# Attention and mixture of experts in one kernel: port neighbours moved apart, weight pieces moved to the seam, tile counts read earlier

## What was changed

Five edits, all of order; no instruction of work is added or removed.

```diff
-            def scatter(i):
+            def scatter(i, *tiles):
...
-                for o in range(2):
+                for o in tiles or range(2):
...
             for i in range(1, NPR):
                 if i >= 2:
                     inverse_roots_x2(i - 2)
+                if i >= 3:
+                    scatter(i - 3, 0)
+                if i >= 2:
+
+                    pool.wait_ge(xn2_ready, i - 1)
                 if i + 1 < NPR:
                     low_context(i + 1)
                 if i >= 3:
-                    scatter(i - 3)
+                    scatter(i - 3, 1)
...
-            mix(AHEAD, 0)
             pool.wait_ge(list_ready, 7)
             settle(pool)
             n, places = tiles_used(pool), last_places(pool)
+            mix(AHEAD, 0)
...
             def load(t, u):
-                if isinstance(t, int) and t == AHEAD + 2:
-                    act.wait_ge(list_ready, 3)
...
                 evacuate_x(t + 1)
+                if known(t):
+                    act.wait_ge(list_ready, 7)
+                    count.extend((tiles_used(act), last_places(act)))
+                evacuate_y(t - 1, (u - 1) % 4)
                 load(t + 2, (u + 2) % 4)
-                evacuate_y(t - 1, (u - 1) % 4)
                 high_g(t)
...
             mix(AHEAD, 0)
-            act.wait_ge(list_ready, 7)
-            n, places = tiles_used(act), last_places(act)
+            n, places = count
...
             low_channels(kT_lo, kT_hi, bank[4], bk_s, kT_ready, kT_lo_ready, 1)
+            normalise(2)
             for i in range(1, NPR):
...
-                if i + 1 < NPR:
+                if 1 < i < NPR - 1:
                     normalise(i + 1)
...
                 if i >= 6:
-                    low_piece(1, 3 * i - 18)
+                    low_piece(1, 2 * i - 12)
...
                 if i >= 6:
-                    low_piece(1, 3 * i - 17)
+                    low_piece(1, 2 * i - 11)
                 attend(i - 1)
                 if i >= 2:
                     maxima(i - 2)
-                if i >= 6:
-                    low_piece(1, 3 * i - 16)
...
                 if i + 1 == NPR:
                     residual(i - 1)
+                    low_piece(1, 4)
...
             rank_slots(NPR - 3)
             statistics2(NPR - 2)
             slots(NPR - 3)
+            low_piece(1, 5)
             normalise2(NPR - 2)
```

More of the change, by code:

```diff
@@ L1075, in high_g @@
                     nc.scalar.copy(g_hi[:, k:end, :].rearrange("p k n -> p (k n)"), b[:, 0:(end - k) * P]).then_inc(g_hi_ready, 1)
+            count = []
             def mix(t, u):
```

## What the kernel has to compute

```python
q, k, v = heads(layernorm(x), Wq, bq), heads(ctx, Wk, bk), heads(ctx, Wv, bv)      # 16 heads of 16
q_prime = relu(einsum('bhnd,fd->bhnf', q, Wqf))                                     # 64 features
k_prime = relu(einsum('bhnd,fd->bhnf', k, Wkf)) * mask
kv = einsum('bhnf,bhne->bhfe', k_prime, v)
out = einsum('bhmf,bhfe->bhme', q_prime, kv) / (q_prime . sum(k_prime) + 1e-8)
x = x + out @ Wo.T + bo
# second block: 8 experts, the best two of each token, width 896
probs = softmax(layernorm(x) @ gate_w); topk_w, topk_idx = top_k(probs, 2); topk_w /= sum(topk_w)
rows sorted by expert: h = silu(rows @ w1[e]) * (rows @ w3[e]); y = h @ w2[e]
x = x + sum over the two experts of topk_w * y
```

## Where the time went without the edit

| | |
|---|---|
| median of 3 runs | 469.48 us (468.16 to 470.0) |
| the profiled execution | 470.5 us, of which its span is 468.7 us |
| PE busy | 430.1 us, 92% of the span |
| ACT, DVE, POOL busy | 228.3, 216.8, 208.5 us |
| mean granted clock of TensorE | 0.982 of full speed |

### One profiled run, no edit

One profiled execution on the slowest core, in us unless ns is written; L12 is line 12 of the kernel. 1 busy time (PEld: TensorE's weight loads), 2 busy tenths in 40 slices (PEclk: granted clock), 3 DMA queues, 4 the chain that ended last, 5 costly groups with the idle time before them and its releaser, 6 DMA issues.

```text
span 468.7 us, 12203 instructions
## 1 busy us (share of the span) xinstructions
PE 430.1 (92%) x3921; PEld 396.5 (85%) x3922; DVE 216.8 (46%) x582; ACT 228.3 (49%) x477; POOL 208.5 (44%) x209
## 2 busy tenths in 40 slices
PE   3889899999989999889999999799999999999970
PEld 2779788888878888779999999699999999999970
DVE  4457888768976785232332331232432333333320
ACT  3667677678765533556233641552363373323320
POOL 4424084655444551497621491473258168121211
PEclk9999999999999999999999999899999999999995
DMA  8734021271146238418452128117211212121121
GB/s 253 193 129 156 24 91 58 82 283 56 39 144 240 69 125 221 130 24 269 144 151 35 34 34 261 23 34 255 37 34 30 40 23 34 34 34 30 31 36 11
DMA packets 34523, 46.10 MB, mean 98 GB/s; under 512 B 3488, under 2 KB 29344, under 8 KB 34464
## 3 DMA queue, kind: packets, MB, share of 16 engines
q1 hardware_dynamic: 22304, 31.82, 20.3%
q0 software_dynamic: 6576, 8.82, 10.9%
q10 hardware_dynamic: 5584, 4.76, 3.6%
HBM read 32.63 MB, written 12.76 MB: 97 GB/s over the span
## 4 chain that ended last, share of the span: by engine, by line
PE 69%; DVE 9%; DMA 6%; issue 5%; POOL 5%; ACT 3%; ACTq 1%; POOLq 1%; DVEq 0%
PE bank L809 29%; PE twin L828 15%; DMA out_rows<-qf,x_all 5%; PE bank L847 4%; PE twin L662 3%; PE bank L542 3%; POOL w_lo L481 2%; PE bank L544 2%; PE bank L543 2%; PE bank L588 2%; DVE w_lo L1222 2%; DVE raw L1146 2%; PE bank L605 2%; PE twin L674 2%; PE twin L787 1%
## 5 line engine op out<-in xcount | busy, mean ns | idle before, releaser
L491 POOL DMA_INDIRECT out_rows<-qf,x_all x35 | 54.6, 1560 | 149.8 <-ACT qf L1051 143.4
L809 PE MATMUL bank<-w_hi,c_hi 128*128 (+1 forms) x280 | 106.1, 379 | 2.7 <-POOL w_lo L481 1.5
L809 PE MATMUL bank<-w_lo,c_hi 128*128 (+1 forms) x280 | 103.1, 368 | 0.0
L828 PE MATMUL twin<-w_hi,kv_halves 128*128 (+1 forms) x490 | 96.1, 288 | 3.2 <-DVE kv_halves L1328 2.4
L1322 DVE TENSOR_TENSOR x_all<-bank,x_all 128x448 f32<-128x448 f32 x70 | 43.4, 623 | 115.6 <-ACT x_all L1070 115.5
L1070 ACT ACTIVATE x_all<-bank 128x448 f32<-128x448 f32 x70 | 37.8, 543 | 93.4 <-PE bank L809 87.8
L828 PEld LDWEIGHTS twin<-w_hi,kv_halves 128*128 128x128 f32 x490 | 78.3, 190 | 4.1 <-DVE kv_halves L1328 2.7
L481 POOL TENSOR_TENSOR w_lo<-raw,w_hi x18 | 76.0, 4419 | 12.2 <-ACT w_hi L1063 12.2
L809 PE MATMUL bank<-w_hi,c_lo 128*128 (+1 forms) x280 | 80.2, 368 | 0.0
L1328 DVE TENSOR_TENSOR kv_halves<-bank,kv_halves 128x512 fp32r<-128x512 f32 x66 | 38.6, 624 | 75.2 <-ACT kv_halves L1075 75.2
L828 PE MATMUL twin<-w_lo,kv_halves 128*128 (+1 forms) x245 | 69.1, 282 | 0.0
(11 more groups left out here) (219 smaller groups left out, 708.7 us busy)
## 6 DMA issues: line engine op xcount, KB each, us to landing
raw<-in_w SPq DMA_DIRECT2D x24, 896.0 KB, 7.4
x_all<-bucket ACTq DMA_DIRECT2D x31, 129.0 KB, 2.1
raw<-in_ctxT SPq DMA_DIRECT2D x8, 256.0 KB, 3.5
out_rows<-x_all SPq DMA_DIRECT2D x8, 256.0 KB, 2.1
bucket<-pad_rows SPq DMA_DIRECT2D x13, 129.0 KB, 2.6
x_all<-in_x SPq DMA_DIRECT2D x2, 512.0 KB, 6.8
x_all<-bucket SPq DMA_DIRECT2D x6, 129.0 KB, 2.3
x_all<-in_x SPq DMA_DIRECT2D x1, 768.0 KB, 6.7
```

Source lines behind the costliest of these rows:

```text
L491: pool.indirect_dma_start(out=out, out_offset=bass.IndirectOffsetOnAxis(ap=x_in[:, v, D:D + 1].bitcast(U32), axis=0), in_=y[:, v, :], in_o ...
L809: last = nc.tensor.matmul(bank[b][:, 0:MC], stationary[:, k, :], w[:, bass.ds(at + (of + k * M + c * MC), MC)], start=(k == 0 and part == ...
L828: last = nc.tensor.matmul(bank[6][:, 0:D], stationary[:, k, :], w[:, bass.ds(at + (2 * W13 + k * D), D)], start=(k == 0 and part == 0 and ...
```

## Timing with the edit

Change in run time: -1.2%.

The changed kernel takes 465.44 us, the median of 17 runs (462.83 to 471.11), and the kernel before 470.47 beside it (17 runs, 468.16 to 474.67): a ratio of 0.9883, 95% interval 0.9861 to 0.9905, or 5.5 us. The ratio leaves out the executions in a slower state of the chip (three of the 17 of the changed kernel), the medians do not. The profiled execution spans 463.0 us in place of 468.7, 5.7 less, where the sum of the prediction was 5.65. The median itself lies 1.6 above the forecast of 463.8, of which 1.0 is the median of before (470.47 here, 469.48 at the forecast); it is inside the range, and 0.4 above the forecast's own bracket of 462.5 to 465. The sum holds, but not by its own terms.

The account below looks back on a forecast made before the run. PE is busy for 92% of the span, so only its waits can be won. Attention -4.65, then -1.4, -0.1, +0.4 and +0.1 sum to -5.65: 470.5 to 464.85 profiled, 463.8 from the median; range 460.9 to 466.8.

Parts of the forecast that it names:

- (a): Step 1: normalising step 2's rows ahead of the loop lets PE start L631 earlier; gain 1.1, bounds 0.4 and 1.1.
- (b), step 2: Low context behind normalise2 frees L1195, so the low half of the queries comes earlier; gain 1.0, bounds 0.1 and 1.6.
- If a piece loses 1.28 there: Step 2: a second weight piece slowed beside L402 or the bias addition makes the attention result late for PE's L698.
- (b), steps 3 and 4: Low context behind normalise2 there: DVE's chain wins 1.0, gives back 0 to 1.3; gain 0.4 each, bounds 0 and 0.8.
- Rival 2: Steps 2 to 4: collisions move, pieces lose 1.3, attention result late; gain 3.9 or 3.5, 465.6 to 466.0; chance 0.15.
- (b), step 5: Low context behind normalise2 in step 5, which has no weight piece; gain 0.3.
- some 2.6: Attention steps: waits added to POOL hold back low_context by this many us (two scatters of 1.0 to 1.3), costed at nothing.
- (c): Weight pieces moved out of steps 6 and 7 into the seam: gains 0.65 and 1.0, seam costs 0.2, bounds 0 and 0.6.
- (d): Tile counts read earlier on ACT, so tile 5's weight halves start earlier; gain 1.4, bounds 0.6 and 2.6.
- (e): Mixture, load behind evacuate_y: nothing in plain tiles, -0.1 at second round, +0.4 at third, +0.1 at the end.
- rival 4: Mixture: a load costing over 1.78 ahead of high_g delays the silu in about 30 tiles; slower, 473; chance 0.03.
- The prediction's own sign: Mixture from tile 8 on: if longer by more than 1 us, (e) was costed wrongly.

Follow-up runs that it names:

- rows_back: Changed kernel with the rows of step 2 normalised inside step 1 again; ratio 0.9896 to the kernel before.
- low_context_back: Changed kernel with POOL's low context straight behind the inverse roots again, no wait, four scatters behind it; ratio 0.9933 to the kernel before.
- piece_moved: Changed kernel with DVE's second weight piece of steps 3 and 4 moved behind the maxima; ratio 0.9805 to the kernel before.
- low_context_last: Changed kernel with all four scatters ahead of POOL's low context from step 3 on; ratio 0.9900 to the kernel before.
- pieces_back: Changed kernel with three weight pieces in step 6 and three in step 7 again, none in the seam; ratio 0.9912 to the kernel before.
- counts_back: Changed kernel with ACT's reading of the counts back behind high_g of tile 4; ratio 0.9926 to the kernel before.
- both_load_first: Changed kernel with second piece of steps 3 and 4 and seam's sixth piece behind the maxima, load ahead of evacuate_y again; ratio 0.9805, median 461.23 us.

## Looking back

### Why the prediction was right, point by point

- **(a)** 1.1 forecast, 1.17 measured, by the mechanism named; DVE's two instructions take 0.73 at 24.20. rows_back shows it alone.
- **(b), step 2**: 1.0 forecast, 1.58 measured. The step "If a piece loses 1.28 there" went the other way: POOL paid (2.05), and POOL had time; the second piece lost 0.3 (1.38).
- **(b), steps 3 and 4**: 0.4 each forecast, but 0.04 and 0.17 lost. This step failed. Rival 2 was right for these two places: the second piece lost 1.3, and the attention result, without slack at L703, was late by all of it. low_context_back and piece_moved show both halves. The forecast went between the bounds where the row it rested on, the 2.36 of the earlier trace rows, already showed a whole piece paying.
- **(b), step 5**: 0.3 forecast, 0.35 measured. The wait added to POOL cost nothing, as forecast, but it held the low context back more than the "some 2.6" of the prediction: in step 3 it ends 5.93 behind the start of the step and not 1.54, 4.4 later, with some 1.8 to spare (low_context_last).
- **(c)**: step 6 0.65 forecast, 0.49 measured: 0.68 for the piece (low_context_back) less 0.19 for the collision that (b) brings in. But with (c) undone and (b) in place the step takes 15.81 as well (pieces_back): either edit alone ends the collision of the third piece, and beside (b) part (c) brought nothing here. Step 7: 1.0 forecast, 1.04 measured, 0.49 of wait left. Seam: +0.2 forecast, +0.62 measured, just past the upper bound. The cause was named (POOL's small instructions) but its size taken too low: L381 alone lost 0.96, and ACT's wait absorbed 0.3.
- **(d)**: 1.4 forecast, 2.0 measured; the wait of 1.50 went and that of 1.47 stayed (1.59). Mis-sized by 0.6: the weight halves start 2.87 behind the output and not 3.5. By counts_back (5.87) the counts had cost 3.0 there and not 2.6, and by the 5.28 of before the load adds 0.59 and not 0.85.
- **(e)**: +0.4 forecast in all, some +1.7 measured: 3.0 lost, 1.3 won on the mean at the second turn (20.3 against 21.6, the same ten and three profiles). The 3.0 is shown; the 1.3 is not, since the ten profiles range from 18.9 to 22.1 there and the three from 20.4 to 22.4. The step that failed is "In a plain tile ACT then idles 1.78 before the next silu, so 0.85 fits in", taken for all tiles. It fits in there. But in the tiles where ACT makes weight halves these stand ahead of the silus, and the idle time ahead of them is ACT's own register loads. This is the mechanism of rival 4 (the second silu is delayed), but in three tiles it needs no threshold, since nothing is idle there that the 0.85 could go into, and it acts at the third turn too (+0.4 forecast there; tiles 24 and 25 took 0.55 and 1.46 more than the 17.39 of before). In the plain tiles the 1.78 that rival 4 has to exceed was not reached, as forecast. The prediction's own sign came true: from tile 8 on the mixture is longer by over 1 us.

Sum in this pair of profiles: attention 3.80 less (4.65 forecast), counts 2.0, mixture 1.2 more, start and end 1.1 less by chance. Errors of 0.6 to 1.3 us of both signs, and that chance, made a sum that is right to 0.1: by its size it is luck.

The Trainium skill, page "SBUF — State Buffer", section "SBUF: two separate sides", has DVE and GpSimd exclude each other on a shared pair of ports. The traces agree that one waits out nearly the whole of the other: 2.40, 2.05, 1.68. Its sentence that whichever starts first wins does not sort them by the starts a trace records: the piece at 44.77 won against L402 at 44.93, the one at 62.20 lost against L402 at 62.36, with the same 0.16 between them.

### What to carry to other kernels

Before an instruction is put into an engine's idle time, look at that idle time in every kind of tile and not in the plain one, and look at what the engine's sequencer does in it. Here the idle time ahead of the weight halves was the engine's own register loads and branches, under the names of three releasers ("issue", PE, DMA), and nothing fitted into it. When two engines stretch each other's instructions, cost the pair with the full length of the other on the one whose result has no slack, and place the flexible one (here a weight piece) where the chain waits for a third engine. A sum that comes out right should still be checked term by term: here a better kernel lay in the terms that were wrong.

### What was not expected of the hardware

Waits of PE near 1.5 us were followed by the lower clock in some executions: at the 1.55 of low_context_back, the 1.69 of pieces_back and the 1.49 of counts_back the granted clock fell to 0.50, for 6.8, 13.7 and 3.4 us; the first two cost 2.9 and some 5.5 us. Behind the two waits of 1.53 of the kernel before it stayed at 1.00. At the second turn tile 17 took 9.3 to 9.9 behind waits of 1.60 to 2.36 in six profiles (granted clock 0.83 to 0.89 in it) and 8.4 behind waits of 0.9 to 1.3 in six (1.00), but also 8.33 behind 2.51 and 1.70 (1.00). In step 0 of two profiles (pieces_back, both_load_first) PE waited 2.35 and 2.34 before L636, where it waits 0.65 in the others, the granted clock fell to 0.50 for 3.4 us behind it, and the step took 13.7 for 11.0. So a wait that is taken away may bring twice its length in the median, as the 1.55 of low_context_back with its 3.1, and nothing in one profile of before shows it.
